# Layer 0's experts in three fp32r terms and the token gather in two, in a two-layer audio tower

## The edit

The operands of layer 0's experts are split into a high part, rounded to fp32r, and a low part, the rest. The weights are split once, by GpSimd, ahead of the second layer norm (high parts into `z_hi` and `z_lo`, unused between the attentions; low parts in the place of the fp32 weights themselves). z, the gathered tokens and the hidden values are split on VectorE and ScalarE. Each fp32 matmul of the experts becomes three fp32r matmuls (high x high, high x low, low x high); each gather becomes two, with the one-hot matrix written as fp32r. Up projections run two experts ahead. Some semaphores are merged and `cmp2` moves into the arena.

```diff
...
+        def rounded(name, cols, slot):
+
+            with nc.sbuf_tensor(name + "_at", [128, slot * 2048], F32):
+                with nc.sbuf_tensor(name, [128, cols], FR) as t:
+                    return t
+
+        ex_r = [rounded(f"ex_r{n}", NE * SL, s) for n, s in enumerate((8, 6))]
+        z_hm_r = [rounded(f"z_hm_r{n}", NB * D, s) for n, s in enumerate((4, 16))]
+        onehot_t = rounded("onehot_r", NE * SL, 13)
...
             for b in range(NB):
                 pe.wait_ge(oneh, b // BG + 1)
-                last = mm(ps[b // 2][:, (b % 2) * NE * CAP:(b % 2 + 1) * NE * CAP], z[:, b, :],
-                          onehot[:, b, :, :].rearrange("p e j -> p (e j)"), start=True, stop=True)
+                if b % BG == 0:
+                    pe.wait_ge(zr_s, 2 * (b // BG) + 2)
+                for n in range(2):
+                    last = mm(ps[b // 2][:, (b % 2) * NE * CAP:(b % 2 + 1) * NE * CAP], zr[n][:, b, :],
+                              onehot_r[:, b, :], start=n == 0, stop=n == 1)
                 if b % 2:
                     last.then_inc(ga_mm, 1)
...
+            def three_terms(out, w_at, k, x_hi, x_lo, first, last):
+
+                w = slice(w_at, w_at + D)
+                for n, (wt_n, x_n) in enumerate(((ew_hi[k][:, w], x_hi), (ew_hi[k][:, w], x_lo), (ew_lo[k][:, w], x_hi))):
+                    ins = mm(out, wt_n, x_n, start=first and n == 0, stop=last and n == 2)
+                return ins
+
             def expert_up(e):
+                if e >= 2:
+                    pe.wait_ge(e1_ev, 2 * (e - 1))
                 for c in range(2):
-                    mm(ps[2 * (e % 2) + c][:, 0:SL], B("ew1")[:, (2 * e + c) * D:(2 * e + c + 1) * D],
-                       ex[:, e, :, :].rearrange("p b j -> p (b j)"), start=True, stop=True).then_inc(e1_mm, 1)
+                    three_terms(ps[2 * (e % 2) + c][:, 0:SL], (2 * e + c) * D, 0, ex_parts[0][:, e, :], ex_parts[1][:, e, :],
+                                True, True).then_inc(e1_mm, 1)
...
-            pe.wait_ge(ex_ev, NB // 2)
+            pe.wait_ge(ew_split, 4)
+            pe.wait_ge(ex_lo_s, NB // 2)
             expert_up(0)
+            expert_up(1)
             for e in range(NE):
-                if e + 1 < NE:
-                    expert_up(e + 1)
+                if e + 2 < NE:
+                    expert_up(e + 2)
                 gates_across(e)
-                pe.wait_ge(e1_ev, 2 * e + 2)
+                pe.wait_ge(hm_lo_s, e + 1)
                 if e >= 2:
                     pe.wait_ge(e2_ev, e - 1)
                 for c in range(2):
-                    last = mm(ps[4 + e % 2][:, 0:SL], B("ew2")[:, (2 * e + c) * D:(2 * e + c + 1) * D],
-                              hm[:, e % 2, c, :], start=c == 0, stop=c == 1)
+                    last = three_terms(ps[4 + e % 2][:, 0:SL], (2 * e + c) * D, 1, hm_parts[0][:, e % 2, c, :],
+                                       hm_parts[1][:, e % 2, c, :], c == 0, c == 1)
                 last.then_inc(e2_mm, 1)
...
-                fn(ex[:, :, 2 * n:2 * n + 2, :].rearrange("p e b j -> p b e j"),
+                fn(ex[0][:, :, 2 * n:2 * n + 2, :].rearrange("p e b j -> p b e j"),
                    ps[n][:, 0:2 * NE * CAP].rearrange("p (b e j) -> p b e j", b=2, e=NE), ACT.Copy).then_inc(ex_ev, 1)
             for e in range(NE):
                 if e >= 2:
-                    act.wait_ge(e2_mm, e - 1)
+                    act.wait_ge(hm_lo_s, e - 1)
                 for c in range(2):
                     act.wait_ge(e1_mm, 2 * e + c + 1)
                     fn(hm[:, e % 2, c, :], ps[2 * (e % 2) + c][:, 0:SL], ACT.Gelu,
                        bias=B("eb1")[:, 2 * e + c:2 * e + c + 1]).then_inc(e1_ev, 1)
+                act.wait_ge(e1_ev, 2 * e + 2)
+                if e >= 2:
+                    act.wait_ge(e2_mm, e - 1)
+                fn(hm_parts[0][:, e % 2], hm[:, e % 2], ACT.Copy).then_inc(hm_hi_s, 1)
...
+            pool.wait_ge(wb_in, 16)
+            pool.wait_ge(q_mm, G)
+            pool.wait_ge(kvp_mm, 2 * G)
+            pool.wait_ge(k_elu, G)
+            pool.wait_ge(q_elu, G)
+
+            def weights_low(k, name):
+                pool.wait_ge(ew_split, 2)
+                nc.gpsimd.tensor_tensor(ew_lo[k], B(name), ew_hi[k][:].bitcast(F32), ALU.subtract).then_inc(ew_split, 1)
+
+            for k, name in enumerate(("ew1", "ew2")):
+                nc.gpsimd.tensor_copy(ew_hi[k][:], B(name)).then_inc(ew_split, 1)
+            weights_low(0, "ew1")
             rsqrt(1)
+            weights_low(1, "ew2")
             rsqrt(2)
             rsqrt(3)
...
+            for g in range(G):
+                dve.wait_ge(norm_[3], g + 1)
+                V.tensor_copy(grp(zr[0], g), grp(z, g)).then_inc(zr_s, 1)
+                dve.wait_ge(zr_s, 2 * g + 1)
+                V.tensor_tensor(grp(zr[1], g), grp(z, g), grp(zr[0], g).bitcast(F32), ALU.subtract).then_inc(zr_s, 1)
...
-                V.tensor_tensor(grp(onehot, g).rearrange("p b e j -> p (b e) j"),
+                V.tensor_tensor(grp(onehot_r, g).rearrange("p b (e j) -> p (b e) j", e=NE),
                                 posl[:, g * nbe:(g + 1) * nbe, None].to_broadcast([L, nbe, CAP]),
                                 C("slot", L)[:, None, :].to_broadcast([L, nbe, CAP]), ALU.is_equal).then_inc(oneh, 1)
+            for n in range(NB // 2):
+                dve.wait_ge(ex_ev, n + 1)
+                V.tensor_tensor(ex[1][:, :, 2 * n:2 * n + 2, :].rearrange("p e b j -> p b e j"),
+                                ps[n][:, 0:2 * NE * CAP].rearrange("p (b e j) -> p b e j", b=2, e=NE),
+                                ex[0][:, :, 2 * n:2 * n + 2, :].rearrange("p e b j -> p b e j").bitcast(F32),
+                                ALU.subtract).then_inc(ex_lo_s, 1)
+
+            def hidden_low(e):
+                dve.wait_ge(hm_hi_s, e + 1)
+                if e >= 2:
+                    dve.wait_ge(e2_mm, e - 1)
+                V.tensor_tensor(hm_parts[1][:, e % 2], hm[:, e % 2], hm_parts[0][:, e % 2].bitcast(F32), ALU.subtract)\
+                    .then_inc(hm_lo_s, 1)
+
+            hidden_low(0)
+            hidden_low(1)
             for e in range(NE):
                 dve.wait_ge(gt_tr, e + 1)
                 V.tensor_copy(gatedT[:, 4 * e:4 * e + 4, :].rearrange("p q l -> p (q l)"), ps[6 + e % 2][0:HC, 0:4 * L])\
@@ -1347,6 +1421,8 @@
                 dve.wait_ge(e2_mm, e + 1)
                 V.tensor_scalar(oT[:, :, e, :], ps[4 + e % 2][:, 0:SL].rearrange("p (b j) -> p b j", b=NB),
                                 B("eb2")[:, e:e + 1], None, ALU.add).then_inc(e2_ev, 1)
+                if e + 2 < NE:
+                    hidden_low(e + 2)
...
```

More of the change, by code:

```diff
@@ L112, in sem @@
             return ctx.enter_context(nc.semaphore(name))
+        def rounded(name, cols, slot):
[5 more added lines that the diff above has]
+        onehot_t = rounded("onehot_r", NE * SL, 13)
         arena = sb("arena", [128, NSLOT * 2048 + 128])
-        z_hi, z_lo = sb("z_hi", [128, NB * LZ], FR), sb("z_lo", [128, NB * LZ], FR)
+        z_hi, z_lo = sb("z_hi", [128, 2048], FR), sb("z_lo", [128, 2048], FR)
         w_hi, w_lo = sb("w_hi", [128, NQKV], FR), sb("w_lo", [128, NQKV], FR)
         wa = sb("wa_sb", [128, NWA])
+        with nc.sbuf_tensor("ew_lo_at", [128, WB["ew1"][0]], F32):
+            with nc.sbuf_tensor("ew_lo", [128, 2 * NE * F0], FR) as ew_lo_t:
+                pass
         wb = sb("wb_sb", [128, NWB])
+        assert WB["ew1"][0] % 8 == 0 and WB["ew2"][0] == WB["ew1"][1]
         wt = sb("wt_sb", [128, D + 1 + NB])
@@ L152, in build @@
         zT = region(7, T)
-        z_pad = [t[:].rearrange("p (b l) -> p b l", b=NB) for t in (z_hi, z_lo)]
+        z_pad = [t[:, 0:NB * LZ].rearrange("p (b l) -> p b l", b=NB) for t in (z_hi, z_lo)]
         w_taps = region(8, 9 * D)
@@ L168, in build @@
         wqkv = region(15, NQKV, off=64)
-        onehot = region(13, NE * SL, L).rearrange("p (b e j) -> p b e j", b=NB, e=NE)
+        onehot = onehot_t[0:L, :].bitcast(F32).rearrange("p (b e j) -> p b e j", b=NB, e=NE)
+        onehot_r = onehot_t[0:L, :].rearrange("p (b c) -> p b c", b=NB)
+        zr = [t[0:L, :].rearrange("p (b d) -> p b d", b=NB) for t in z_hm_r]
+        ew_hi = (z_hi, z_lo)
+        ew_lo = [ew_lo_t[:, 2048 * k:2048 * (k + 1)] for k in range(2)]
         gated = region(2, NE * SL, L).rearrange("p (b e j) -> p b e j", b=NB, e=NE)
-        ex = region(8, NE * SL).rearrange("p (e b j) -> p e b j", b=NB, e=NE)
+        ex = [t[:].rearrange("p (e b j) -> p e b j", b=NB, e=NE) for t in ex_r]
+        ex_parts = [t[:].rearrange("p (e n) -> p e n", e=NE) for t in ex_r]
+        hm_parts = [t[:, 0:4 * SL].rearrange("p (r c n) -> p r c n", r=2, c=2) for t in z_hm_r]
         hm = region(10, 4 * SL).rearrange("p (r c n) -> p r c n", r=2, c=2)
@@ L234, in build @@
         cmp1 = sb("cmp1", [128, NE, NB])
-        cmp2 = sb("cmp2", [128, NT, NE])
+        cmp2 = region(7, NT * NE).rearrange("p (t e) -> p t e", t=NT)
```

(57 more changed lines are left out.)

## The program it belongs to

```python
def _L0_ffn_ref(x, Wg, W1, b1, W2, b2):          # x (16, 123, 128), W1 (8, 128, 256), W2 (8, 256, 128)
    S = jax.nn.softmax(x @ Wg, axis=-1)
    G, I = jax.lax.top_k(jnp.swapaxes(S, 1, 2), k)                      # k = 30 of 123
    ex = jnp.take_along_axis(x[:, None], I[..., None], axis=2)
    hmid = gelu(jnp.einsum('bekh,ehf->bekf', ex, W1) + b1[None, :, None, :])
    out = jnp.einsum('bekf,efh->bekh', hmid, W2) + b2[None, :, None, :]
    vals = G[..., None] * out
    return jnp.zeros_like(x).at[jnp.arange(b)[:, None, None], I].add(vals)

h = _L0_tok_ref(x, ...)
h = h + _L0_attn_ref(_layernorm(h), ...)
h = h + _L0_ffn_ref(_layernorm(h), ...)
h = h + _L1_attn_ref(_layernorm(h), ...)
h = h + _L1_ffn_ref(_layernorm(h), ...)
```

## The kernel as it stood

| what | value |
|---|---|
| median of 3 runs | 411.94 us (410.01 to 412.79) |
| the profiled execution: its own time, its span | 410.02 us, 408.2 us |
| busy PE, DVE, ACT, POOL | 312.4, 242.2, 206.1, 150.6 us |
| mean granted TensorE clock | 0.904 |
| chain that ended last, by engine | PE 49%, DVE 26%, ACT 9%, issue 6%, POOL 5%, DMA 4% |
| one-hot matrices and gather | 132.5 to 142.9 us |
| experts, from first up to last down projection | 143.6 to 173.05 us |
| GpSimd busy without a gap of over 0.1 us | 41.1 to 52.5 us and 133.7 to 143.5 us |
| GpSimd idle | 52.5 to 73.3 us |

### Profiler output for the unedited kernel

The page is one execution under the profiler, slowest core; times in us unless marked ns, Lnnn a source line. Parts: engine busy times, 40 slices in busy tenths (PEclk is TensorE's granted clock), DMA queues, the critical chain, the costliest instruction groups (busy, mean ns, idle before and its releaser), DMA issues.

```text
span 408.2 us, 6815 instructions
## 1 busy us (share of the span) xinstructions
PE 312.4 (77%) x2279; PEld 246.1 (60%) x2280; DVE 242.2 (59%) x662; ACT 206.1 (50%) x572; POOL 150.6 (37%) x190
## 2 busy tenths in 40 slices
PE   0489878587162899995999679999888239898992
PEld 0369776444062745494898558888777216665662
DVE  5896657707635723446667768888965733454441
ACT  2447652677561353248557877888752003333430
POOL 0223910604770800019000234454551052767753
PEclk9999999789655799999999969999998558999998
DMA  8920000000000000000699980095405021222220
GB/s 300 419 52 2 1 2 0 3 0 0 0 0 1 2 0 0 1 2 0 140 159 199 147 149 5 10 392 212 136 2 126 0 53 30 73 63 62 68 47 7
DMA packets 26768, 29.19 MB, mean 72 GB/s; under 512 B 17138, under 2 KB 22229, under 8 KB 26224
## 3 DMA queue, kind: packets, MB, share of 16 engines
q1 hardware_dynamic: 24896, 24.75, 22.8%
q0 software_dynamic: 1840, 4.03, 3.7%
HBM read 21.72 MB, written 7.55 MB: 72 GB/s over the span
## 4 chain that ended last, share of the span: by engine, by line
PE 49%; DVE 26%; ACT 9%; issue 6%; POOL 5%; DMA 4%; POOLq 0%; DVEq 0%; ACTq 0%
PE ps L364 10%; PE ps L580 5%; PE ps L648 4%; PE ps L738 3%; PE ps L660 3%; PE ps L528 3%; PE ps L753 3%; PE ps L551 3%; DMA arena<-rows,take 3%; PE ps L588 3%; DVE st L1128 3%; DVE arena L1159 2%; PE ps L621 2%; ACT arena L802 2%; PE ps L521 2%
## 5 line engine op out<-in xcount | busy, mean ns | idle before, releaser
L364 PE MATMUL ps<-cc,arena 123*123 123x123 f32 (+5 forms) x435 | 70.7, 297 | 50.0 <-ACT arena L802 20.7
L364 PEld LDWEIGHTS ps<-cc,arena 123*123 123x123 f32 (+5 forms) x435 | 55.5, 168 | 81.0 <-issue 47.1
L1083 POOL TENSOR_TENSOR arena<-arena,sums 123x492 f32<-123x492 f32 x32 | 31.9, 1006 | 72.3 <-DVE sums L1387 72.2
L951 ACT ACTIVATE arena<-ps,nmax 123x123 f32<-123x123 f32 x128 | 45.3, 404 | 11.0 <-DVE nmax L1382 11.0
L1035 POOL TENSOR_TENSOR shift<-mv,cc 123x4 f32<-123x4 f32 x19 | 6.1, 320 | 95.5 <-DVE mv L1131 94.5
L993 ACT ACTIVATE arena<-ps 128x128 f32<-128x128 f32 x23 | 6.4, 278 | 56.8 <-PE ps L364 56.8
L802 ACT ACTIVATE arena<-arena,shift,rs 123x128 f32<-123x128 f32 x60 | 24.6, 483 | 19.4 <-POOL shift L1042 19.4
L1095 POOL DMA_INDIRECT arena<-rows,take x23 | 22.6, 984 | 25.6 <-DVE take L1497 18.9
L951 ACT ACTIVATION_READ_ACCUMULATOR arena<-ps,nmax 123x1 f32 x128 | 31.8, 248 | 0.0
L1105 POOL DMA_INDIRECT out<-arena,give x23 | 23.1, 1005 | 21.9 <-DVE arena L1521 15.1
L1512 DVE TENSOR_TENSOR arena<-ps,arena 128x512 f32<-128x512 f32 x23 | 15.9, 692 | 24.6 <-PE ps L738 24.6
(11 more groups left out here) (231 smaller groups left out, 778.8 us busy)
## 6 DMA issues: line engine op xcount, KB each, us to landing
arena<-fw SPq DMA_DIRECT2D x2, 2048.0 KB, 10.7
v_rows<-wb_sb SPq DMA_DIRECT2D x4, 960.0 KB
arena<-v_rows SPq DMA_DIRECT2D x4, 960.0 KB
arena<-fb SPq DMA_DIRECT2D x1, 2560.0 KB, 9.6
wb_sb<-wb SPq DMA_DIRECT2D x1, 2392.0 KB, 14.9
arena<-xT SPq DMA_DIRECT2D x4, 500.0 KB, 7.3
rows<-arena SPq DMA_DIRECT2D x8, 240.0 KB
arena<-wc SPq DMA_DIRECT2D x1, 832.0 KB, 8.4
```

The lines of the kernel that those rows point to most:

```text
L364: return nc.tensor.transpose(out, in_, ident[0:p, 0:p])
L951: last = fn(col(es[i % 2][u % 2], 4 * (u // 2) + a), ps[4 + u][0:L, a * L:(a + 1) * L], ACT.Exp, bias=nmax[:, u, a:a + 1], accum_out=sums[ ...
L1083: nc.gpsimd.tensor_tensor(half, half, sums[:, 2 * (i % 2) + 1, u, :, None].to_broadcast([L, 4, L]), ALU.mult).then_inc(es_n, 1)
```

## A guess before measuring

The prediction took TensorE to bound the gather and experts before, and VectorE the stretch ahead of the experts after. Its terms, -4.8 + 1.4 + 0.5 = -2.9 us, gave 409.0 us, range 405.0 to 413.0.

## On the chip

Change in run time: +2.5%.

The changed kernel takes 421.53 us (median of 4 runs, 420.14 to 422.95) against 411.84 us (four runs); the ratio is 1.0254, 95% interval [1.0207, 1.0301]. It is slower by 9.7 us. The profiled execution spans 421.0 us; mean granted TensorE clock 0.865 against 0.904.

What follows compares the result with a forecast made beforehand.

Steps and rivals of the forecast that it cites:

- GpSimd's splitting of the expert weights: Ahead of the experts: about 8.5 us of GpSimd work fits its idle time from 60 to 73 us; VectorE works from PSUM.
- the PSUM-fed neighbours: VectorE operations reading PSUM weren't slowed beside GpSimd, 0.64 us each; eight low parts ahead of the experts take about 4.9 us.
- The experts: Layer 0's experts: 3.04 us each on TensorE instead of 3.64 us, so 4.8 us less over eight.
- A loss of 1.4 us: Ahead of the experts: one-hot operations and low parts on VectorE start up projections at about 145.0 us instead of 143.58 us.
- The start of the experts: First expert: the split's latency of about 2.2 us is hidden by up projections two ahead, save perhaps 0.5 us.
- a rise of the clock after about 4.5 us of gather: Token gather, kernel before: TensorE's clock had risen to full speed only after about 4.5 us of gather.
- the strongest way to end slower: Clock falls in 3 to 4 us idle before experts, GpSimd delays attention: about 414 us; slower by over 1%, chance 0.12.
- The token splits: Ahead of the experts: splitting the tokens fits before the gate logits are done, with no term in the sum.
- The forecast's gain: Whole kernel: -4.8 us in the experts, +1.4 us ahead of them, +0.5 us at the first, -2.9 us in all.

## Afterwards

### Why the prediction was wrong

**The step that failed.** The forecast, 409.0 us in 405 to 413, put GpSimd's splitting of the expert weights into GpSimd's idle time from 60 to 73 us, free of charge, "VectorE works there from PSUM". That is true of the wide operations and false of one of 16 columns, whose inputs, a constant mask and the sums of the keys, both lie in SBUF. GpSimd ran two casts of 1.89 us and a subtraction of 4.50 us there. VectorE's operation, 0.17 us by itself, took 1.64, 1.39 and 4.14 us, on a chain that is VectorE back to back, and the attention's output projection started at 76.9 instead of 70.3 us. This stall, 6.6 us of the 9.7 us by which the kernel got slower, is the main cause. With GpSimd's splits moved behind its rsqrt work for the second layer norm, where VectorE idles, the kernel took 413.3 us, ratio 1.0066 [1.0034, 1.0099] instead of 1.0254 [1.0207, 1.0301]: about 7.7 of the lost us came back. With the splits left in place and that single operand read from PSUM, every such operation took 0.16 us and the kernel 414.6 us, ratio 1.0100 [1.0070, 1.0130]. So it is neither GpSimd's load nor the semaphores, but an operation with two SBUF inputs that waits until the GpSimd operation beside it is done. The splitting was also priced too low, at about 8.5 us: the four operations took 12.8 us, but the fourth, 4.52 us, ran where VectorE was idle and cost nothing.

The Trainium skill, page "SBUF — State Buffer", section "Who interferes with whom", says the same: a VectorE instruction with two SBUF inputs contends with a GpSimd instruction that reads SBUF, and whichever starts second waits until the first is done. The traces here agree: 4.14 us instead of 0.17 us beside a subtraction of 4.50 us, and 0.16 us with one input in PSUM.

The trace of before held the warning, in a smaller size: two operations whose inputs all lie in SBUF, 0.7 us by themselves, took 1.43 and 1.75 us beside GpSimd's bias additions of 41.1 to 52.5 us. VectorE's timeline (start us, us, engine, line, instruction, output<-inputs):

```profile
46.93 1.43 DVE L1216 TENSOR_TENSOR arena<-arena 123x512 f32<-123x512 f32 x1 [1.04 <-ACT arena L852]
48.28 1.75 DVE L1220 TENSOR_TENSOR arena<-arena 128x492 f32<-128x492 f32 x1
...
53.64 0.69 DVE L1216 TENSOR_TENSOR arena<-arena 123x512 f32<-123x512 f32 x1 [2.33 <-ACT arena L852]
```

The forecast had used the PSUM-fed neighbours (0.64 us each, not slowed) and never asked which operations of the idle window had two inputs in SBUF. In the stall the length that counts is not that of VectorE's operation but what is left of GpSimd's.

**The experts: right in mechanism and steady rate.** 3.04 us per expert were forecast and 3.03 us measured. A loss of 1.4 us was forecast ahead of them, since the one-hot matrices and the low parts on VectorE bound the shorter gather; 1.2 us were measured (12.3 us from the first one-hot matrix to the experts against 11.1 us; 1.7 us more than in a second execution of the kernel before).

**The start of the experts: mis-sized.** The sum allowed 0.5 us, for the latency of the first split, and nothing for the clock; the first 18 matmuls took 6.87 us, at a granted clock of 0.56, instead of 3.9 us. TensorE had been idle for much of the time before, 6.6 us busy in 12.3 us, since the shorter gather waits for VectorE's one-hot matrices and low parts. In the kernel before, where the gather keeps TensorE at work until 142.9 us, the clock was 1.00 from 140 us on, before the experts began. (The forecast read a rise of the clock after about 4.5 us of gather; by the row it used, 138 to 140 us at 0.82, it is about 5 us.) With filler matmuls in these gaps, whose results are overwritten unread, the same 18 took 3.90 us and the whole stretch of the experts 31.3 us: 4.5 us less than the 35.8 us of before, where 4.3 us were forecast. Without fillers it took 34.0 us, a gain of 1.8 us. The forecast named the clock, joined with a delay by GpSimd's work, as the strongest way to end slower, but priced the two together at about 414 us, where 421.5 us were measured, and kept both out of its sum.

**The token splits: missed.** They were called free. But VectorE's subtractions for the low parts of z have two SBUF inputs, and by the rows they hold up GpSimd's rsqrt work of the last group, this time with VectorE first. VectorE's timeline of the changed kernel, then GpSimd's:

```profile
121.62 0.69 DVE L1370 TENSOR_TENSOR z_hm_r<-arena,z_hm_r 123x512 fp32r<-123x512 f32 x1
122.23 0.42 DVE L1368 CAST z_hm_r<-arena 123x512 fp32r<-123x512 f32 x1
122.69 0.71 DVE L1370 TENSOR_TENSOR z_hm_r<-arena,z_hm_r 123x512 fp32r<-123x512 f32 x1
...
127.00 3.48 DVE L1368 CAST z_hm_r<-arena 123x512 fp32r<-123x512 f32 x1 [1.77 <-ACT arena L836]
```

```profile
121.77 0.59 POOL L1080 TENSOR_TENSOR shift<-shift,rs 123x4 f32<-123x4 f32 x1
122.33 0.38 POOL L1073 TENSOR_TENSOR shift<-mv,cc 123x4 f32<-123x4 f32 x1
...
122.97 1.57 POOL L1079 TENSOR_TENSOR rs<-rv,cc 123x4 f32<-123x4 f32 x1
...
126.78 3.43 POOL L1118 TENSOR_TENSOR w_lo<-arena,w_hi 128x1536 fp32r<-128x1536 f32 x1
```

and GpSimd's of the kernel before:

```profile
115.97 0.20 POOL L1042 TENSOR_TENSOR shift<-shift,rs 123x4 f32<-123x4 f32 x1
116.12 0.20 POOL L1035 TENSOR_TENSOR shift<-mv,cc 123x4 f32<-123x4 f32 x1
...
116.59 1.04 POOL L1041 TENSOR_TENSOR rs<-rv,cc 123x4 f32<-123x4 f32 x1
```

GpSimd's first operation, 0.20 us by itself, lasts until 122.36 us, just after the subtraction that VectorE began before it ends (122.31 us); the third ends 1.1 us after the next subtraction (123.40 us), near its own 1.04 us. The second ends just after a cast of VectorE (122.65 us). The last rows of the first two timelines show that a cast of VectorE from SBUF to SBUF waits too: 3.48 us instead of 0.42 us beside GpSimd's 3.43 us. It costs nothing only by luck: the subtraction behind it ends at 131.21 us, the gate logits at 131.23 us.

From the statistics of the last group but one to the end of the gate logits the chain took 12.3 us (118.9 to 131.2) instead of 11.4 us (113.1 to 124.5). A second trace of the kernel before shows 11.4 us again, and the trace with GpSimd's weight splits moved 12.3 us, but no run took these operations away, so the cause is read from the rows and not isolated.

**The second attention: partly open.** It isn't touched, yet the stretch from the scatter to its first scores took 66.9 us in the profiled execution against 61.1 us, at a granted clock of 0.88 against 0.98. A second execution of the kernel before took 64.1 us at 0.92, so about half of this is the execution that was profiled. The rest isn't only the luck of one trace: the mean granted clock over the whole kernel was 0.861 to 0.878 in the four executions of the changed kernel, 0.868 to 0.888 in ten with the splits moved, and 0.882 to 0.905 in fifteen of the kernel before on the same chip as these ten. With fillers ahead of the experts and of the second attention and the splits moved it was 0.887 to 0.900. These means don't say where the clock was lost, and the start of the experts is a part of it. That TensorE's idle times cost the clock there is shown: with fillers ahead of the projections their first 48 matmuls took 5.76 us instead of 8.63 us. That the change makes it worse isn't: the kernel with these fillers took 418.3 us, ratio 1.0192 [1.0149, 1.0236], an interval that overlaps the changed kernel's. The cause of this loss stays open.

**The sum.** Against the second execution of before the profiled execution lost 6.5 us to the first attention's stall, 1.3 us in norms and gate, 1.7 us ahead of the experts, gained 1.8 us in them, and lost 2.8 us in the second attention and 1.4 us after it: 12.0 us with rounding. The medians differ by 9.7 us; the profiled execution, 422.8 us, was the second slowest of the four. The 1.4 us behind the second attention, where nothing was changed, stay unexplained.

The forecast's gain did not appear even without the two losses. With GpSimd's splits moved and fillers in both places the kernel took 410.9 us, ratio 0.9983 [0.9952, 1.0014] to the kernel before. By its trace the experts' stretch was 4.5 us shorter than in the second execution of before, but the stretch from the one-hot matrices to the experts was 2.6 us longer (0.8 us of it the fillers), the norms and gate 1.1 us and the end 1.2 us.

### What to carry to other kernels

Before work is moved into GpSimd's idle time, list VectorE's operations in that window by where their inputs lie: one tiny operation with two SBUF inputs on the critical chain pays for what is left of each GpSimd operation beside it, and here a cast from SBUF to SBUF did too. Read one input from PSUM, or put the GpSimd work where VectorE idles. A matmul stretch that is shortened behind a slower engine opens gaps, and the next dense stretch then starts at half clock: here the experts gained 1.8 us instead of 4.5 us. When the clock differs in a part that the change doesn't touch, take a second trace of the kernel before, ahead of any explanation.

### What the runs showed of the hardware

Two executions of the same kernel, with TensorE's idle times the same, had different clocks in the same stretch. The first trace of before ran from 184 to 200 us at a granted clock of 1.00, with an idle time of TensorE of 2.7 us in it; the second took 7.36 us instead of 5.77 us for the 48 matmuls that follow the same idle time. In the changed kernel the same pattern, 6.15 us later, met a clock of 0.62 and then 0.50 (stretch, its length, busy time of PE, weight loads, DVE, ACT and POOL, clock, DMA share and GB/s):

```profile
194.00:198.00 4.00, 3.70 (x10) 2.89 (x11) 0.87 (x2) 2.95 (x8) 3.92 (x5) 0.62 0.00 0
198.00:202.00 4.00, 1.73 (x11) 1.26 (x10) 2.04 (x4) 2.03 (x4) 2.21 (x2) 0.93 0.00 0
202.00:206.00 4.00, 3.54 (x16) 3.55 (x17) 0.40 (x1) 0.00 (x0) 0.00 (x0) 0.50 0.72 179
```

The Trainium skill, page "TensorE: Matmul & The Clock Gate", section "Part 1: The HAM clock gate", says that the clock follows recent activity as seen by a monitor that runs free of the kernel, so that the same kernel shows a different number of slow matmuls from run to run. The two traces of before agree, 61.1 and 64.1 us for one stretch. A difference of 3 us between single traces of this kernel is therefore no evidence of its own.
